# Expert routing and scatter moved into the attention before it, in two expert groups, and a reordered local attention

## The edit

Routing becomes a class whose steps are called from the plans of narrow attention and retention: logits, exponential, two rounds of the maximum, counting, slots, owner of each tile. The token blocks are transposed there too, copied to a ring of three buffers and scattered by GpSimd. There are two groups, of 24 and 8 blocks (55 + 23 = 78 tiles). The experts' weights are loaded during the attention into a buffer ("hall") that the attention has done with. In the expert layer the combines of units 0, 1 and 2 (four blocks each) come among the tiles of the second group, the other five after the last tile.

```diff
-GROUPS = [(0, 6), (6, 26), (26, 32)]
+GROUPS = [(0, 24), (24, 32)]
+XTR = 3
# narrow_attention; NS = 12 steps a unit, 16 units
+    for g in range(len(GROUPS)):
+        plan[3 + 17 * g].append(("logits", g, 0))
+        plan[14 + 17 * g].append(("count", g, 0))
+        for at, stage in ((5, "exponential"), (8, "first"), (11, "second"), (16, "place"), (18, "owner")):
+            route_at[at + 17 * g] = (stage, g)
+    for n in range(NCH):
+        u = n // 2 * QUADS + 2 + n % 2
+        plan[u * NS + 1].append(("turnx", n, 0))
+        for x in range(4):
+            scatter_at[u * NS + 4 + x] = 4 * n + x
...
+                    if i in scatter_at:
+                        routed.pool_scatter(scatter_at[i], 0, pool)
+                        routed.pool_scatter(scatter_at[i], 1, pool)
...
+                sp.wait_ge(pv_done, 3 * QUADS * NS)
+                sp.wait_ge(split_step, 16 * (BATCH - 1))
+                sp.dma_start(hall[:, 0:EXPERTS * WALL], wall).then_inc(routed.wall_in, 16)
# retention; 8 steps a batch, a prelude of 8
+        plan[-7 + 7 * g].append(("logits", g, 0))
+        plan[-3 + 7 * g].append(("count", g, 0))
+        for at, stage in ((-6, "exponential"), (-5, "first"), (-4, "second"), (-2, "place"), (-1, "owner")):
+            route_at[at + 7 * g] = (stage, g)
+    for n, S in enumerate((6, 9, 13, 18, 21, 23, 25, 27)):
+        plan[S].append(("turnx", n, 0))
...
+                    for n in {1: (0,), 2: (1, 2), 3: (3, 4, 5, 6, 7)}.get(b, ()):
+                        for x in range(4):
+                            routed.pool_scatter(4 * n + x, 0, pool)
+                            routed.pool_scatter(4 * n + x, 1, pool)
# experts
-    due = {0: FIRST[1] + 20, 1: FIRST[2] + 6, 2: FIRST[2] + 9, 3: FIRST[2] + 12, 4: FIRST[2] + 15}
+    due = {n: FIRST[1] + 10 + 4 * n for n in range(3)}
```

In local attention the division by the sum of the exponentials moves from the output to the exponentials. The sums come from the exponentials' own accumulation in place of a column of ones in the values, GpSimd multiplies the exponentials by the inverse, and the value product gives its result already transposed. The orders of ScalarE, GpSimd and VectorE change:

```diff
+                                                 accum_out=sums[:, sl, par, j:j + 1])
...
-                                mm = nc.tensor.matmul(sv_ps[rows(win), sl, par, j * VW:j * VW + VW],
-                                                      pt[:, sl, par, j, rows(win)], of[:, 2 * j + par], ...)
-                def turn_o(i):            # four transposes of the normalised output
+                                mm = nc.tensor.matmul(
+                                    sv_ps[WD * par:WD * par + WD, sl, 0, j * P + WINDOW * win:...],
+                                    of[:, 2 * j + par], pt[:, sl, par, j, rows(win)], ...)
# ScalarE: exponentials(i + 1), square(i + 3), copy_ot(i), ... becomes
+                        exponentials(i + 1, 0)
                         square(i + 3)
                         copy_ot(i)
+                        exponentials(i + 1, 1)
# GpSimd
+                def weigh(i, par):
+                    pool.wait_ge(inverted, 2 * i + par + 1)
+                    pool.wait_ge(vmix_ready, 2 * i + 2)
+                    nc.gpsimd.tensor_tensor(ex[:, sl, par], ex[:, sl, par], inv[...].broadcast_to([P, PAIRS, P]), ALU.mult)
# VectorE: tops(i+1), normalise(i), norms(i+3), rotate_straight(i+3), store(i), rotate_across(i+3) becomes
+                    tops(i+1), unit_keys(i+2), invert(i+1, 0), rotate_straight(i+3), rotate_across(i+3),
+                    invert(i+1, 1), store(i), norms(i+3)
```

More of the change, by code:

```diff
@@ L518, in _ @@
                             evacuate(job)
+                    if i in route_at and route_at[i][0] == "exponential":
+                        routed.act_exponential(route_at[i][1], act)
                     if t == 3 + LAG:
@@ L531, in _ @@
                 nc.gpsimd.memset(kx[:], 1.0).then_inc(kx_preset, 1)
-                nc.gpsimd.memset(vq[:], 0.0).then_inc(vq_preset, 1)
-                pool.wait_ge(vq_preset, 1)
-                nc.gpsimd.memset(vq[:, :, :, :, HD:HD + 1], 1.0).then_inc(vq_preset, 1)
+                for half in range(2):
+                    nc.gpsimd.memset(vq[half], 0.0).then_inc(vq_preset, 1)
+                    pool.wait_ge(vq_preset, 2 * half + 1)
+                    nc.gpsimd.memset(vq[half][:, :, :, HD:HD + 1], 1.0).then_inc(vq_preset, 1)
                 def split_maxima(u):
@@ L685, in _ @@
                             add(a)
+                        elif kind in ("logits", "count"):
+                            dve.wait_ge(ab_full, number[kind, a, n] + 1)
+                            got = ab[:, number[kind, a, n] % 2, 0]
+                            if kind == "logits":
+                                routed.dve_tops(a, got, dve)
+                            else:
+                                routed.dve_ranks(a, got, dve)
+                            dve.sem_inc(ab_read["dve"], 1)
+                    if i in route_at:
+                        stage, g = route_at[i]
+                        if stage == "first":
+                            routed.dve_first(g, dve)
+                        elif stage == "second":
+                            routed.dve_second(g, dve)
+                        elif stage == "place":
+                            routed.dve_place(g, dve)
+                        elif stage == "owner":
+                            routed.dve_owner(g, dve)
             @block.sync
@@ L1134, in experts @@
         s = Scope(nc, ctx, name)
[L1135 to L1138, removed]
         b2 = s.sb("b2", [P, EXPERTS * D]) if biased else None
[L1141 to L1153, removed]
+        wall, ident = hall[:, 0:EXPERTS * WALL], routed.ident
+        gates, slots, owner = routed.gates, routed.slots, routed.owner
         xin, xT = s.sb("xin", [P, XR, QB, P]), s.sb("xT", [P, 2, QB, P])
@@ L1163, in experts @@
         xT_ps, comb_ps = s.ps("xT_ps", [P, QB, P]), s.ps("comb_ps", [P, QB, P])
[L1164 to L1171, removed]
+        bias_in = s.sem("bias_in")
         loaded = [s.sem(f"loaded{r}") for r in range(XR)]
@@ L1192, in _ @@
             def _(sp):
-                for dst, src in tables_in:
-                    sp.dma_start(dst, src).then_inc(table_in, 16)
-                sp.dma_start(wall[:], w["wall"]).then_inc(wall_in, 16)
                 def load(b):
                     g, t, n = batches[b]
-                    sp.wait_ge(scattered[g], 32 * (GROUPS[g][1] - GROUPS[g][0]))
+                    for unit in range(GROUPS[g][0] // 4, GROUPS[g][1] // 4):
+                        sp.wait_ge(routed.unit_sent[unit], 128)
                     if b >= XR:
@@ L1206, in _ @@
                     load(b)
+                    if biased and b == 1:
+                        sp.dma_start(b2[:], w["b2"].broadcast_to([P, EXPERTS * D])).then_inc(bias_in, 16)
             @block.tensor
             def _(pe):
[L1210 to L1233, removed]
                 def turn(b):
@@ L1299, in _ @@
             def _(act):
[L1300 to L1308, removed]
                 def fetch(t):
                     g = batches[batch_of[t]][0]
[L1312 removed]
+                    act.wait_ge(routed.owner_ready, g + 1)
                     e = nc.scalar.value_load(owner[0:1, t:t + 1], min_val=0, max_val=EXPERTS - 1)
@@ L1492, in add @@
                                             ALU.add).then_inc(added, 1)
-                dve.wait_ge(table_in, 16 * len(tables_in))
-                for g in range(NG):
-                    route_group(g)
                 if biased:
-                    dve.wait_ge(owner_ready, NG)
+                    dve.wait_ge(routed.owner_ready, NG)
                 copy_xT(0)
@@ L1587, in layout_experts, with retention @@
     t["f2_b2"] = I["L2_ffn_down_b"].reshape(1, EXPERTS * D)
-def retention(nc, name, w, c, xn, res, norm):
+def retention(nc, name, w, c, xn, res, norm, routed, hall, wall):
     STEPS = 8
@@ L1608, in retention @@
         plan[S] = jobs
+    route_at = {}
+    for g in range(len(GROUPS)):
+        plan[-7 + 7 * g].append(("logits", g, 0))
[4 more added lines that the diff above has]
+        plan[S].append(("turnx", n, 0))
     number, read_by = {}, []
@@ L1835, in _ @@
                     for job in plan[S]:
-                        if job[0] == "gate":
+                        if job[0] in ("gate", "turnx"):
                             evacuate(job)
+                    if S in route_at and route_at[S][0] == "exponential":
+                        routed.act_exponential(route_at[S][1], act)
                     if i == 6 and done:
@@ L1867, in _ @@
                                             dq[:].broadcast_to([P, TPB, P]), ALU.mult).then_inc(qdec_ready, 1)
+                    for n in {1: (0,), 2: (1, 2), 3: (3, 4, 5, 6, 7)}.get(b, ()):
+                        for x in range(4):
+                            routed.pool_scatter(4 * n + x, 0, pool)
+                            routed.pool_scatter(4 * n + x, 1, pool)
+            @block.sync
+            def _(sp):
+                sp.wait_ge(roped, BATCH)
+                sp.wait_ge(kr_ready, BATCH)
+                sp.dma_start(hall[:, 0:EXPERTS * WALL], wall).then_inc(routed.wall_in, 16)
             @block.vector
@@ L1947, in _ @@
```

(71 more changed lines are left out.)

388 lines of the change are left out of this document (235 added, 153 removed).

## What the kernel has to compute

```python
x = x + _L0_attn_ref(xn, ...) + _L0_ffn_ref(xn, ...)   # L0_ffn: two layers of local attention (8 heads of 64) + GEGLU
xn = _layernorm(x); x = x + _L1_attn_ref(xn, ...) + _L1_ffn_ref(xn, ...)   # causal attention, 16 heads of 8; experts
xn = _layernorm(x); x = x + _L2_attn_ref(xn, ...) + _L2_ffn_ref(xn, ...)   # retention; experts with biases
xn = _layernorm(x); x = x + _L3_attn_ref(xn, ...) + _L3_ffn_ref(xn, ...)   # latent attention over heads; switch layer
# an expert layer: softmax over 8 experts, the best two of each token, SwiGLU 128 -> 256 -> 128, weighted sum
scores = softmax(x @ gate_w.T); top_scores, sel = top_k(scores, 2)
y = silu(x_sorted @ w1[e]) * (x_sorted @ w3[e]) @ w2[e];  out[token] += y * score
```

## Baseline

| what | us |
|---|---|
| median of three runs (lowest, highest) | 3042.42 (3030.61, 3051.52) |
| profiled execution, its span | 3044.31, 3042.5 |
| TensorE busy in the span | 2278.2 (75%) |
| VectorE | 1942.1 (64%) |
| ScalarE | 1299.3 (43%) |
| GpSimd | 1156.4 (38%) |

### Its profile

How to read it: one execution, slowest core, us unless ns; L and a number is a source line. 1 busy time by engine, 2 the same in 40 slices (tenths; PEclk the granted TensorE clock), 3 DMA queues, 4 the chain that set the end, 5 groups by cost and what they waited for, 6 DMA issues and landing times. The chain is left out here.

```text
span 3042.5 us, 51219 instructions
## 1 busy us (share of the span) xinstructions
PE 2278.2 (75%) x19048; PEld 1512.5 (50%) x19048; DVE 1942.1 (64%) x3121; ACT 1299.3 (43%) x2648; POOL 1156.4 (38%) x983
## 2 busy tenths in 40 slices
PE   5776777879677877848777778759678767756886
PEld 4664555554355555422222222349556566745764
DVE  4997777753577773367777677235347554537993
ACT  1111666653466664215556565437223345512211
POOL 3663455520345550013131311171622054338990
PEclk8998999989899998968899898879789868978996
DMA  1003000000000000021111110133210033210000
GB/s 36 1 1 92 15 1 2 1 9 1 32 1 2 2 1 8 6 73 54 33 53 33 56 30 12 44 102 93 65 53 2 2 111 105 61 39 1 1 1 29
DMA packets 92991, 95.97 MB, mean 32 GB/s; under 512 B 14380, under 2 KB 74574, under 8 KB 91726
## 3 DMA queue, kind: packets, MB, share of 16 engines
q1 hardware_dynamic: 62094, 64.81, 7.2%
q0 software_dynamic: 8192, 16.79, 1.9%
q10 hardware_dynamic: 22464, 11.14, 1.2%
HBM read 52.54 MB, written 39.78 MB: 30 GB/s over the span
## 5 line engine op out<-in xcount | busy, mean ns | idle before, releaser
L509 ACT ACTIVATE a_pr<-a_st 128x512 f32<-128x512 f32 (+1 forms) x512 | 267.0, 577 | 231.4 <-PE a_st L401 229.4
L632 DVE TENSOR_REDUCE a_tops<-a_ab 128x8 f32<-128x1024 f32 (+1 forms) x240 | 262.4, 1148 | 126.3 <-PE a_ab L308 122.5
L824 PE MATMUL a_ct_ps<-a_ident,a_pv 128*128 128x128 f32 x2048 | 254.3, 284 | 81.8 <-DVE a_pv L950 81.8
L2306 POOL TENSOR_TENSOR f0w_rnorm<-f0w_clipped,f0w_minus_half 128x16 f32<-128x16 f32 x64 | 185.5, 2899 | 331.4 <-DVE f0w_clipped L2330 331.4
L824 PEld LDWEIGHTS a_ct_ps<-a_ident,a_pv 128*128 128x128 f32 x2048 | 242.8, 198 | 111.4 <-DVE a_pv L950 110.8
L2234 ACT ACTIVATE f0w_ex<-f0w_sv_ps,f0w_shift,f0w_rnorm 128x128 f32<-128x128 f32 x512 | 185.4, 467 | 203.5 <-DVE f0w_shift L2366 203.5
L308 PE MATMUL a_ab<-a_kx,a_qx 48*128 48x128 bf16 (+3 forms) x1152 | 156.3, 301 | 121.7 <-DVE a_tops L632 47.7
L1316 ACT ACTIVATE f_wc<-f_wall 128x772 f32 x170 | 143.6, 847 | 150.7 <-PE f_y_ps L1262 148.6
L401 PE MATMUL a_st<-a_qx,a_kx 51*128 51x512 bf16 (+3 forms) x768 | 198.9, 358 | 3.5 <-ACT a_pr L509 1.7
L417 PE MATMUL a_ob<-a_pr,a_vq 128*32 128x512 f32 (+3 forms) x1536 | 191.8, 574 | 10.6 <-ACT a_osum L483 10.0
L1252 PE MATMUL f_h_ps<-f_xT,f_wc 128*128 128x128 f32 x1360 | 189.5, 285 | 5.6 <-DVE f_xT L1450 5.5
(11 more groups left out here) (331 smaller groups left out, 5338.3 us busy)
## 6 DMA issues: line engine op xcount, KB each, us to landing
a_stacked<-a_part SPq DMA_DIRECT2D x48, 256.0 KB, 3.8
f_xin<-slots_x SPq DMA_DIRECT2D x38, 256.0 KB, 3.2
slots_y<-f_y ACTq DMA_DIRECT2D x38, 256.0 KB, 2.4
f_wall<-in_f_wall SPq DMA_DIRECT2D x2, 3088.0 KB, 11.6
a_kx<-a_stacked SPq DMA_DIRECT2D x32, 192.0 KB, 3.6
a_qx<-a_stacked SPq DMA_DIRECT2D x32, 192.0 KB, 4.8
slots_x<-f0w_zeros SPq DMA_DIRECT2D x1, 3008.0 KB, 16.3
slots_x<-f0w_zeros SPq DMA_DIRECT2D x2, 1216.0 KB, 11.7
```

The source lines that it names most:

```text
L509: nc.scalar.activation(pr[:, i % PRS, e, at:CH], st[:, n % STB, 0:CH - at], ACT.Exp, scale=SCALE8).then_inc(exp_done, 1)
L632: nc.vector.tensor_reduce(out, ab[:, sl, :, 0:cols].rearrange("p j (a n) -> p j a n", n=P), AX.X, ALU.max).then_inc(ab_read["dve"], 1)
L824: mm = nc.tensor.matmul(ct_ps[:, 0:P], pv[:, i % 2, g].rearrange("p h d -> p (h d)"), ident[:], start=g == 0, stop=g == HEADS - 1)
L2306: nc.gpsimd.tensor_tensor(rnorm[:, i % 2], clipped[:, i % 2], minus_half[:], ALU.pow).then_inc(rnorm_ready, 1)
```

## On the chip

The kernel now needs 2.9% less time.

| | us |
|---|---|
| kernel before, median of four runs (lowest, highest) | 3046.97 (3030.61, 3053.51) |
| kernel after, median of four runs (lowest, highest) | 2957.70 (2955.05, 2959.55) |
| ratio, 95% interval | 0.9714 [0.9672, 0.9756] |
| span of the profiled execution after | 2953.3 |
| TensorE, VectorE, ScalarE, GpSimd busy in it | 2294.0, 1869.9, 1331.3, 1223.5 |

The account below looks back on a forecast made before the run. Expert layers were bound by routing, scatter waits and GpSimd's gathers, local attention by its VectorE-ScalarE loop: 3042 - 130 + 30 given back - 25 = 2917, shaded to 2925 us, range 2865 to 2985.

Parts of the forecast that it names:

- Expert layers, 130 us predicted: Two expert layers: from attention's last add to last gather and sum, 182 us against about 247; 65 us saved in each.
- routing and first scatters ahead of the first tile: Expert layer's start: routing and scatter move inside the attention, so the first 42 us before VectorE's first tile go.
- the hole before the second group: Expert layer: VectorE's 24.1 us wait for the middle group's scatters goes once scatters run inside the attention.
- the last 64 gathers at 1.25 us: Expert layer's end: GpSimd's gathers set the pace; 64 of 1.25 us add 80 us after 55 tiles of some 92.
- Local attention, 25 us predicted from 10.8 us a block: Local attention's loop: 10.8 instead of 11.2 us a block over 64 blocks saves 25 us.
- the wait for the square: Local attention: VectorE idles 2.3 us for ScalarE's square behind eight exponentials; new order puts the square between the halves.
- the weighings on GpSimd and the accumulations: Local attention: each block gains two GpSimd weighings, about 1.1 us each, between exponentials and transpose, and eight accumulations.
- Given back in narrow attention, 12 us predicted: Narrow attention takes in a routing chain of about 20 us of VectorE; slack leaves a cost of 12 us.
- has slack on VectorE and plans its scatters into steps without masks: Narrow attention: the reason given for charging 12 us for a routing chain of about 20 us of VectorE.
- Given back in retention, 18 us predicted: Retention's short prelude takes most of the routing chain, about 20 us of VectorE, at a cost of 18 us.
- The way named in which it could end slower: Weighings stretch a local block to 13 us (+115) and routing stalls the attentions by 60 us each; slower 0.03.
- about 3090 us: Whole kernel's time named for the slower case: local blocks at 13 us and attentions stalled by 60 us each.

## Review

### Why the prediction held in its total and missed in its terms

The gain is the local attention's. With its new function alone in the kernel before, the kernel takes 2969.4 us instead of 3054.7, ratio 0.9725; with everything it takes 2957.7 instead of 3047.0, ratio 0.9714, and the intervals overlap. The moved routing saves 123 us in the two expert layers and gives 109 back in narrow attention and retention, which now hold it. The prediction, 2925 us with a range of 2865 to 2985, has the outcome in its range, with two errors that partly cancel: 79 us too little given back, 48 us too little gained in local attention. That the total came so near is in part luck, and the prediction had the gain in the wrong place: in the routing, and not in the local attention.

- *Expert layers, 130 us predicted, 123 measured.* The step held: routing and first scatters ahead of the first tile, and the hole before the second group, go (the first tile comes 6 us after the attention's last add, before 42.6); the last 64 gathers at 1.25 us set the end. The stage through f1 lost 60.3 us, that through f2 62.8.

- *Local attention, 25 us predicted from 10.8 us a block.* The term was mis-sized: a block takes 9.95 us instead of 11.16, and 64 x 1.21 = 77 us. The prediction counted the wait for the square and set the weighings on GpSimd and the accumulations against it. It left out that the output's division leaves VectorE, which stands in the loop. VectorE's work falls from 8.6 to 7.6 us a block (the division 0.69 us, a key product that no longer meets GpSimd's copies 0.29), while its idle time hardly falls: the wait for the square, 2.3 us, became 0.4, but 1.75 us of waiting for the score product came in its place. The weighings, 1.04 us each, run on GpSimd beside this; the accumulator reads cost ScalarE 0.09 us for each exponential, 0.7 us a block. The order is needed all the same: with both halves of the exponentials put ahead of the square, and nothing else changed, a block takes 11.79 us (11.48 at full clock) and the kernel 3074.0. No run has the new order with the division left on the output, so how the 1.21 us divide between the two is read from the busy times and not shown.

- *Given back in narrow attention, 12 us predicted, 62 measured.* This step failed: that narrow attention "has slack on VectorE and plans its scatters into steps without masks". Of the two the second was true and without weight: leaving the scatters out saves nothing (652.9 us against 645.0). The first was false: with the chain's results loaded as constants instead, the stretch is 23 us shorter, though the chain is 18 us of VectorE's busy time. Busy for 409 of 583 us is not slack where VectorE stands in a loop with TensorE. And the prediction had no price at all for the eight jobs that transpose token blocks. Leaving them and the scatters out saves 34 us; about 5 are left for logits and counting, taking the two savings as independent. They are not wholly so: without the chain the first twelve steps, which hold 24 blocks of logits, are still 13 us longer than before (54.1 against 41.2). Replacing the transposes by a single small product gives back only 6 of the 34, so the price is not mainly that of TensorE's work.
- *Given back in retention, 18 us predicted, 47 measured.* The reason was right, the prelude does take the chain, and the size was off: with the chain's results loaded as constants 23.5 us go, without the transposed blocks and scatters 8, and about 16 are left; VectorE waits 7.35 us for the 24 blocks of logits there. The chain is dear because operations with two operands in SBUF were held by GpSimd's products: 2.00 to 2.39 us where the same columns take 0.36, some 11 us over six of them. The prediction took the chain at about 20 us of VectorE; in retention it kept VectorE busy for 28.

The way named in which it could end slower had local blocks at 13 us and 60 us lost in each attention. The second half came nearly true (62 and 47); the first did not: a block took 9.95 us with both weighings in it. The time named for that case, about 3090 us, counts the 60 us once; with 60 in each attention the sum is 3042 - 130 + 115 + 120 = 3147.

### What to carry to other kernels

Work moved into a stage with idle engines is not free because no engine there is full: price it by the loop it enters (whose PSUM slot, whose copy, whose order), and look at the granted clock of the host stage before and after. When an operation changes engine, count what the loop gains on the engine it leaves, what it costs on the engine that receives it, and which order of the instructions the gain needs. Move one half of a two-part change alone before crediting both: here one half gave the whole gain and the other moved some 110 us from one stage to others.

### What was unexpected of the hardware

- An instruction of VectorE with two operands in SBUF lasted until a GpSimd product that had started before it was over: 2.00, 2.01 and 2.39 us for 192 columns, against 0.36 beside no such product. The Trainium skill, "SBUF — State Buffer", section "Who interferes with whom", states that an instruction of VectorE with two inputs in SBUF contends with one of GpSimd that reads SBUF, and that the order of issue decides which of them is blocked. The trace agrees: each GpSimd product had started first, and the ends fall within 0.25 us of each other.
- In narrow attention the time spent at half speed, 2 x (1 - clock) x length, was 140 us before and 245 after, for some 10 us more work at full speed by the means of the stretch. At 0.50 TensorE was 95% and 94% busy (29.35 of 31 and 22.65 of 24 us), where between such spells at 1.00, in the kernel before, it was 70% and 74% busy.
- A read of ScalarE's accumulator behind an exponential of 128 x 128 is an instruction of 0.19 us of its own; from start to start it adds 0.09 us (0.36 to 0.45).
- The 64 scatters of 128 rows that GpSimd issues inside narrow attention, 63 us of its time, did not lengthen that stage: it took 652.9 us without them and 645.0 with them.
